# Gram products of two samples per matmul, with ScalarE taking the diagonal blocks

## What was changed

featT gets a fixed place of 32 columns a sample (27 used, the rest zero), with the samples g of two neighbouring quarters side by side. One matmul takes the 64 columns of two samples as stationary and their 2 x 26 columns as moving; of the 64 x 52 products, the two diagonal blocks are wanted. A half of a side now fills all of gram, and ScalarE copies each quarter's own columns into a new SBUF buffer (taken) before the next half may start; the triangle reads taken. The last side of all keeps products of one sample each, read by the triangle from PSUM. To make room for taken, the buffers for raw tables go from 5 to 4. In the code, half of a side is one of the two calls of products.

```diff
-        featT = [sb(f"featT{s}", [P, P * N + S]) for s in range(SIDES)]
+        featT = [sb(f"featT{s}", [P, PARTS // 2, S, 2, S]) for s in range(SIDES)]
...
-        RAW_PLACES = 5
+    RAW_PLACES = 4
...
+        def pair_grams():
+            return gram[:, :, :].rearrange("p (g s) j -> p g s j", s=2)
...
# TensorE, products(i, side, half)
-                    wait(pe, square_ready, i * SIDES + side)
+                wait(pe, gram_taken, (i * SIDES + side) * 2 + half)
                 x = featT[side]
                 for g in range(half * S // 2, (half + 1) * S // 2):
-                    for a in range(P // S):
-                        at = (a * S + g) * N
-                        last = nc.tensor.matmul(gram[a * S:(a + 1) * S, g, 0:N - 1], x[:, at:at + S],
-                                                x[:, at + 1:at + N], start=True, stop=True)
-                if half == 1:
-                    last.then_inc(gram_full, 1)
+                    for t in range(PARTS // 2):
+                                last = nc.tensor.matmul(pair_grams()[2 * t * S:2 * (t + 1) * S, g % (S // 2), :, 0:N - 1],
+                                                x[:, t, g, :, :].rearrange("p s n -> p (s n)"), x[:, t, g, :, 1:N],
+                                                start=True, stop=True)
+                last.then_inc(gram_full, 1)
...
# TensorE, once at the end, in place of products(last, 1, 0) and products(last, 1, 1)
+            def last_products(i):
...
+                for g in range(S):
+                    for a in range(PARTS):
+                        last = nc.tensor.matmul(gram[a * S:(a + 1) * S, g, 0:N - 1], featT[1][:, a // 2, g, a % 2, :],
+                                                featT[1][:, a // 2, g, a % 2, 1:N], start=True, stop=True)
...
# ScalarE: copies into featT, cold and hot
-                nc.scalar.copy(by_sample(side)[:, :, 1 + group[0]:1 + group[-1] + 1].rearrange("p b n -> p n b"),
-                               bankT[k][:, 0:len(group) * P].rearrange("p (n b) -> p n b", b=P)).then_inc(bankT_free[k], 1)
+                nc.scalar.copy(by_sample(side)[:, 1 + group[0]:1 + group[-1] + 1],
+                               bankT[k][:, 0:len(group) * P].rearrange("p (n t s g) -> p n t s g", t=PARTS // 2, s=2, g=S))\
...
+            def take_grams(i, side, half):
+                n = (i * SIDES + side) * 2 + half
+                act.wait_ge(gram_full, n + 1)
+                if half == 0:
+                    wait(act, square_ready, i * SIDES + side)
...
+                for a in range(PARTS):
+                    mine = slice(a * S, (a + 1) * S)
+                    last = nc.scalar.copy(taken[mine, half * S // 2:(half + 1) * S // 2, :],
+                                          pair_grams()[mine, :, a % 2, 0:N - 1])
+                last.then_inc(gram_taken, 1)
...
# ScalarE, step(i)
                 b = i - 1
+                take_grams(b, 1, 0)
+                take_grams(b, 1, 1)
                 copy_hot(i, 0)
...
                 copy_cold(i, 1, 1)
+                take_grams(i, 0, 0)
                 copy_cold(i, 1, 2)
+                take_grams(i, 0, 1)
                 copy_cold(i, 1, 3)
                 copy_cold(i, 1, 4)
...
# VectorE, triangle(i, side)
-                dve.wait_ge(gram_full, i * SIDES + (side + 1))
+                n = (i * SIDES + side) * 2
+                if n < 4 * STEPS - 2:
+                    dve.wait_ge(gram_taken, n + 2)
+                else:
+                    dve.wait_ge(gram_full, n + 1)
                 wait(dve, pairs_ready, i * SIDES + side)
-                nc.vector.transpose(square[:, :, :], gram[:, :, 0:N - 1].rearrange("p g j -> p j g"))\
-                  .then_inc(square_ready, 1)
+                mine = taken[:, :, :] if n < 4 * STEPS - 2 else gram[:, :, 0:N - 1]
+                nc.vector.transpose(square[:, :, :], mine.rearrange("p g j -> p j g")).then_inc(square_ready, 1)
```

More of the change, by code:

```diff
@@ L43, in dlrm_tower @@
     S = 32
+    PARTS = P // S
+    RAW_PLACES = 4
     Q = 4
@@ L127, in dlrm_tower @@
         y_col = sb("y_col", [P, STEPS, SIDES])
-        RAW_PLACES = 5
         RAW = max(max(CH) * D, H1)
-        sizes_of = {"hid1": M1 * SB, "weighed": SIDES * H2, "pairsT": C * SB, "square": (N - 1) * S}
+        sizes_of = {"hid1": M1 * SB, "weighed": SIDES * H2, "pairsT": C * SB, "square": (N - 1) * S, "taken": S * (N - 1)}
         arena = sb("arena", [P, max(RAW_PLACES * RAW, sum(sizes_of.values()))])
@@ L142, in dlrm_tower @@
         square = view["square"].rearrange("p (j i) -> p j i", i=S)
+        taken = view["taken"].rearrange("p (g j) -> p g j", j=N - 1)
         bankT = [pb(f"bankT{k}", [P, 512]) for k in range(NT)]
@@ L169, in dlrm_tower @@
         gram_full = sem("gram_full")
+        gram_taken = sem("gram_taken")
         square_ready = sem("square_ready")
@@ L188, in by_sample @@
         def by_sample(side):
-            return featT[side][:, 0:P * N].rearrange("p (b n) -> p b n", n=N)
+            return featT[side][:, :, :, :, :].rearrange("p t g s n -> p n t s g")
+        def pair_grams():
+            return gram[:, :, :].rearrange("p (g s) j -> p g s j", s=2)
         def row_no_of(h, chunks):
@@ L247, in _ @@
                 load_ids(0, lot)
-            for n in range(RAW_PLACES, HOT):
+            for n in range(RAW_PLACES + 1, HOT):
                 load_raw(n)
@@ L333, in products @@
                         pe.wait_ge(bankT_free[k], i * PER_STEP[k] + BANK[:upto + 1].count(k))
-                    wait(pe, square_ready, i * SIDES + side)
+                wait(pe, gram_taken, (i * SIDES + side) * 2 + half)
                 x = featT[side]
                 for g in range(half * S // 2, (half + 1) * S // 2):
-                    for a in range(P // S):
-                        at = (a * S + g) * N
-                        last = nc.tensor.matmul(gram[a * S:(a + 1) * S, g, 0:N - 1], x[:, at:at + S],
-                                                x[:, at + 1:at + N], start=True, stop=True)
-                if half == 1:
-                    last.then_inc(gram_full, 1)
+                    for t in range(PARTS // 2):
[4 more added lines that the diff above has]
+            def last_products(i):
+                for k in range(NT):
+                    pe.wait_ge(bankT_free[k], (i + 1) * PER_STEP[k])
+                pe.wait_ge(gram_taken, (i * SIDES + 1) * 2)
+                for g in range(S):
+                    for a in range(PARTS):
+                        last = nc.tensor.matmul(gram[a * S:(a + 1) * S, g, 0:N - 1], featT[1][:, a // 2, g, a % 2, :],
+                                                featT[1][:, a // 2, g, a % 2, 1:N], start=True, stop=True)
+                last.then_inc(gram_full, 1)
             def transpose_pairs(i, side):
@@ L462, in _ @@
             last_pairs(last, 0)
-            products(last, 1, 0)
-            products(last, 1, 1)
+            last_products(last)
             last_layer1(last, 0)
@@ L483, in copy_cold @@
                 group = GROUPS[q]
-                nc.scalar.copy(by_sample(side)[:, :, 1 + group[0]:1 + group[-1] + 1].rearrange("p b n -> p n b"),
-                               bankT[k][:, 0:len(group) * P].rearrange("p (n b) -> p n b", b=P)).then_inc(bankT_free[k], 1)
+                nc.scalar.copy(by_sample(side)[:, 1 + group[0]:1 + group[-1] + 1],
+                               bankT[k][:, 0:len(group) * P].rearrange("p (n t s g) -> p n t s g", t=PARTS // 2, s=2, g=S))\
+                  .then_inc(bankT_free[k], 1)
             def copy_hot(i, lot):
@@ L489, in copy_hot @@
                 if i and lot == 0:
-                    act.wait_ge(gram_full, i * SIDES)
+                    act.wait_ge(gram_full, i * SIDES * 2)
                 act.wait_ge(onehot_used, i * NP + LAST_PIECE[lot] + 1)
                 group, first = LOTS[lot], NC + LOTS[lot][0]
-                src = bankT[k][:, 0:len(group) * SB].rearrange("p (n s b) -> p n s b", s=SIDES, b=P)
+                src = bankT[k][:, 0:len(group) * SB].rearrange("p (n b) -> p n b", b=SB)
                 for side in range(SIDES):
-                    last = nc.scalar.copy(by_sample(side)[:, :, first:first + len(group)].rearrange("p b n -> p n b"),
-                                          src[:, :, side, :])
+                    last = nc.scalar.copy(by_sample(side)[:, first:first + len(group)],
+                                          src[:, :, side * P:(side + 1) * P]
+                                          .rearrange("p n (t s g) -> p n t s g", t=PARTS // 2, s=2, g=S))
                 last.then_inc(bankT_free[k], 1)
@@ L503, in place_dense @@
                 for side in range(SIDES):
-                    nc.scalar.copy(by_sample(side)[:, :, 0], dense_in[:, side * P:(side + 1) * P])
+                    nc.scalar.copy(by_sample(side)[:, 0], dense_in[:, side * P:(side + 1) * P]
+                                   .rearrange("p (t s g) -> p t s g", t=PARTS // 2, s=2, g=S))
```

(10 more changed lines are left out.)

## The program it belongs to

```python
combined = jnp.concatenate([dense_features[:, None, :], sparse_features], axis=1)   # 2048 x 27 x 128
interactions = jnp.einsum('bnd,bmd->bnm', combined, combined)
interactions_flat = interactions[:, _TRIU_I, _TRIU_J]                               # i < j
z = jnp.concatenate([dense_features, interactions_flat], axis=1)
h = jnp.concatenate([z, r_dense_features], axis=1)
h = jnp.maximum(h @ W_top1 + b_top1, 0.0)
h = jnp.maximum(h @ W_top2 + b_top2, 0.0)
y = h @ W_top3
```

## Where the time went without the edit

| | |
|---|---|
| time, median of 3 runs | 374.6 us (371.48 to 378.27) |
| profiled execution, its time / its span | 376.35 / 374.5 us |
| PE busy | 334.3 us (89%) |
| PEld busy | 306.3 us (82%) |
| POOL busy | 261.2 us (70%) |
| DVE busy | 222.6 us (59%) |
| ACT busy | 155.4 us (41%) |

### Profiler output for the unedited kernel

One profiled execution on the slowest core, in us unless ns is written; L12 is line 12 of the kernel. 1 busy time (PEld: TensorE's weight loads), 2 busy tenths in 40 slices (PEclk: granted clock), 3 DMA queues, 4 the chain that ended last, 5 costly groups with the idle time before them and its releaser, 6 DMA issues.

```text
span 374.5 us, 13367 instructions
## 1 busy us (share of the span) xinstructions
PE 334.3 (89%) x6048; PEld 306.3 (82%) x6048; DVE 222.6 (59%) x271; ACT 155.4 (41%) x246; POOL 261.2 (70%) x280
## 2 busy tenths in 40 slices
PE   0478887999989999999999999999999996999875
PEld 0478776998889978988899989998898875999774
DVE  3979954934669248934597448914795441950321
ACT  3376232654145443554246432643155520454321
POOL 6778777777777777777777777777777777777000
PEclk9998899999999999999999999999999996999999
DMA  6996223322324212322334213331343213111000
GB/s 236 371 367 205 78 74 110 100 79 72 72 92 115 73 49 96 107 84 63 77 112 100 63 56 106 97 92 55 71 128 83 69 50 56 49 56 49 9 4 0
DMA packets 19235, 35.81 MB, mean 96 GB/s; under 512 B 6672, under 2 KB 9104, under 8 KB 19216
## 3 DMA queue, kind: packets, MB, share of 16 engines
q0 software_dynamic: 8704, 17.84, 17.9%
q1 hardware_dynamic: 10512, 17.72, 14.7%
HBM read 35.53 MB, written 0.01 MB: 95 GB/s over the span
## 4 chain that ended last, share of the span: by engine, by line
PE 70%; POOL 11%; issue 9%; ACT 5%; DVE 2%; DMA 2%; SPq 0%; DVEq 0%
PE bankT L308 33%; PE gram L339 12%; POOL rows L286 11%; PE bankH L361 8%; PE bankT L324 6%; PE bankH L370 5%; PE bankH L359 3%; ACT featT L484 2%; ACT featT L496 2%; DVE onehot L608 2%; DMA ids_wide<-in_hot_ids 1%; PE bankT L404 1%; ACT arena L513 1%; PE bankH L397 1%; PE gram L397 1%
## 5 line engine op out<-in xcount | busy, mean ns | idle before, releaser
L286 POOL DMA_INDIRECT rows<-in_tbl,idx x272 | 260.3, 957 | 84.4 <-issue 82.0
L608 DVE TENSOR_TENSOR onehot<-ids_wide,row_no 128x2048 fp32r<-128x2048 int32 (+1 forms) x72 | 170.2, 2402 | 74.6 <-PE bankT L308 69.0
L308 PE MATMUL bankT<-onehot,table_high 128*128 128x256 f32 x608 | 157.7, 297 | 18.5 <-DVE table_low L590 14.1
L308 PE MATMUL bankT<-onehot,table_low 128*128 128x256 f32 x608 | 153.4, 290 | 1.8 <-issue 1.8
L308 PEld LDWEIGHTS bankT<-onehot,table_high 128*128 128x128 f32 x608 | 120.9, 199 | 21.3 <-issue 21.0
L308 PEld LDWEIGHTS bankT<-onehot,table_low 128*128 128x128 f32 x608 | 121.3, 199 | 0.0
L484 ACT COPY featT<-bankT 128x512 f32<-128x512 f32 (+1 forms) x80 | 83.4, 1094 | 40.7 <-PE bankT L324 40.7
L496 ACT COPY featT<-bankT 128x256 f32<-128x256 f32 (+1 forms) x80 | 43.8, 669 | 119.4 <-PE bankT L308 62.2
L339 PEld LDWEIGHTS gram<-featT 128*32 128x32 f32 x4096 | 46.4, 109 | 27.9 <-issue 24.5
L339 PE MATMUL gram<-featT 128*32 128x26 f32 x4096 | 56.2, 195 | 13.7 <-issue 8.9
L614 DVE STREAM_TRANSPOSE arena<-gram 128x832 f32<-128x832 f32 x16 | 16.8, 1047 | 60.2 <-PE gram L339 60.2
(11 more groups left out here) (39 smaller groups left out, 86.3 us busy)
## 6 DMA issues: line engine op xcount, KB each, us to landing
ids_wide<-in_hot_ids SPq DMA_DIRECT2D x32, 256.0 KB, 3.3
rows<-in_tbl,idx POOLq DMA_INDIRECT x272, 3.0
arena<-in_tbl SPq DMA_DIRECT2D x7, 512.0 KB, 6.5
arena<-in_tbl SPq DMA_DIRECT2D x2, 640.0 KB, 6.8
dense_in<-in_dense SPq DMA_DIRECT2D x8, 128.0 KB, 2.4
ids_wide<-in_hot_ids SPq DMA_DIRECT2D x8, 128.0 KB
wp<-in_w_pairs SPq DMA_DIRECT2D x1, 768.0 KB, 6.4
w2s<-in_w SPq DMA_DIRECT2D x1, 512.0 KB, 6.9
```

Source lines behind the costliest of these rows:

```text
L286: nc.gpsimd.indirect_dma_start(rows[side][:, slot, :], None, cold[slot][:, :], bass.IndirectOffsetOnAxis(ap=idx[:, i * SIDES + side, slot: ...
L308: last = nc.tensor.matmul(o, table[h][x][:, c, :], onehot[n % RING][:, at:at + SB], start=not begun, stop=c == CH[h] - 1 and x == 1, skip_ ...
L608: nc.vector.tensor_tensor(made, given, row_no_of(h0, chunks).broadcast_to(shape), ALU.is_equal)\
```

## Timing with the edit

The kernel now needs 2.2% more time.

| | before | changed |
|---|---|---|
| time, median (lowest to highest) | 376.37 us (371.48 to 378.27), 4 runs | 381.06 us (380.06 to 382.94), 4 runs |
| profiled execution, time / span | 376.35 / 374.5 us | 381.67 / 379.9 us |
| PE, DVE, ACT busy | 334.3, 222.6, 155.4 us | 343.4, 235.5, 203.5 us |
| instructions | 13367 | 9676 |

The changed kernel is slower: ratio 1.0221, 95% interval 1.0118 to 1.0324; whether by more than 2% is not settled. The kernel before was timed again beside two later sets of runs, at 373.83 and 375.25 us (19 executions each), so its median moves by some 2.5 us between sets. Ratios and intervals here are of fast executions alone, while the medians of the kernel before keep its slow ones.

The account below looks back on a forecast made before the run. GpSimd's unbroken row gathers were taken to bound the kernel, with TensorE almost level. Product savings against stalls gave -4 to 0 us before the last gathers, +2 behind: near 374 us, no change, range 369 to 383.

Parts of the forecast that it names:

- GpSimd's gathers as the floor: Row gathers issued without pause, 1.26 us each; a faster TensorE can win about 4 us, GpSimd holds the rest.
- The products: Product instructions outside the last side halved: 0.88 us a half, 3.5 us a step, or nothing if columns set the pace.
- The cost of a copy: ScalarE's four new copies of 416 elements a half: 0.6 us each, 2.4 us a half, 9.6 us a step.
- The feared growth of the copies into featT: ScalarE's 1250 ns copies grow with the 256-byte step; a way to stall TensorE 3 us more a step, 392 us.
- The stalls of a step: TensorE's next products and the triangle wait for ScalarE's copies: 1 to 1.5 us a step, about eating the saving.
- a start delay: One load buffer fewer delays the start by a few us, which TensorE makes up later.
- trail of 4 us: TensorE began the last transposes some 4 us behind the last gathered rows; a faster TensorE could win this.
- The end: In the tail the copies delay side 0's triangle and the last pair transposes: some 2 us more.

## Review

### Why the prediction of no change was wrong

The prediction was 374 us, no change; the time was 381.06 against 376.37 us, ratio 1.0221 (1.0118 to 1.0324). The main cause is the copying of the Gram blocks by ScalarE ahead of the triangle: with the paired matmuls kept and those copies left out, so that the triangle reads PSUM, where the first half's products have by then been overwritten, the kernel took 372.65 us, 8.4 us less. Within one set of runs, the kernel that leaves out only the copies of the last step's side 0, second half, took 379.2 us, and the one that leaves out all of them 6.6 us less.

**GpSimd's gathers as the floor.** Predicted: 34 gathers a step, 1.26 us each, hold the kernel near 370 us whatever TensorE saves. Right: 372.65 us without the copies, over a span of 370.2 us in its profile, with TensorE waiting for gathered rows.

**The products.** Predicted: little to half of their time is saved, up to 3.5 us a step. Wrong: the half of a side that took 1.64 to 2.02 us in a middle step takes 2.08. Clean of gaps, 128 weight loads on 32 columns took 1.18 us, 9.2 ns each; 64 on 64 columns take 1.95 us, 30.5 ns each. Half the instructions, each 3.3 times as dear: what is saved are the gaps in which the weight loads waited for nothing that the profile shows (24.5 us before, 7.2 now), and they do not quite pay for the dearer loads.
**The cost of a copy.** Predicted: 0.6 us, 2.4 us a half. Measured: 0.50 and 2.02. The feared growth of the copies into featT went the other way, from 1250 to 1118 ns.

**The stalls of a step: the step that failed.** Predicted: 1 to 1.5 us of stalls a step, which the saving of the products about pays for, and a start delay that TensorE makes up later, so that the stretch up to the last gathers changes by -4 to 0 us. The size of the stalls was right: 10.4 us of waits of the weight loads in all (5.8 us for copies, 4.6 us for one-hot pieces), 1.5 us a step, of which the length of a step shows 1.1. But there was no saving to pay for them. The step went from 41.2 to 41.85 us by the paired matmuls alone, and to 42.95 with the copies, and so passed the gathers' 42.45. That turns the argument round: while TensorE is faster than the gathers, a delay is made up; once it is slower, the 5.75 us by which it trails the gathers after step 1 stay and grow, to 8.5 us at the end. Without the copies the trail at the end was 2.1 us. That term is +5.8 us against the kernel without copies (last row transposes at 353.46 instead of 347.67). Against the profiled execution of the kernel before it is only 1.4 us, since that execution lost time late: TensorE stood 2.6 us for issue, and then the granted clock was 0.53 (311.7 to 318 us). The prediction read the resulting trail of 4 us as something to be won; in the step before, TensorE had been level with the gathers. The kernel with the new layout alone lost time in the same way at the same place of its profile (2.2 us for issue, then 0.81 over the 9 us from 309 us), so it is more than a single accident, but that every execution has it is not shown.

Part of the trail after step 1 is not due to the copies: the kernel before had 5.2 us there too, and made it up at 41.2 us a step.

**Where the stalls came from.** The prediction counted the copies on ScalarE and named the triangle, but did not follow VectorE's order past it. In one step of the changed kernel's chain of waits (the times are those of its profile) TensorE ends the products at 276.9 us; the copies, VectorE's transpose (1.86 us out of SBUF, 1.05 out of PSUM before) and the triangle follow until 281.8; only then is the next one-hot piece made, for which TensorE, done with the earlier pieces, waits up to 0.6 us until 284.07. Compared matmul by matmul, one middle step is 1.0 us longer than without copies: 0.7 us of it stand there, 0.3 us before the products of side 1. With that piece made ahead of the triangle, and nothing else changed, the kernel took 378.96 us, 2.1 us less, and part of the wait went on to the piece after it.

**The end.** Predicted: +2 us. The wait was right: the last products start 2.2 us later behind the last row transposes (4.5 us instead of 2.3). The whole stretch from there to the end of the span grew by 4.0 us (26.4 instead of 22.4). Letting the last step's triangle of side 0 read PSUM directly took the wait away: 379.2 us, 1.9 us less, and 2.5 us less with the piece made first (376.41 instead of 378.96). A further 1.7 us, an estimate from the share of the clock granted, is a fall to 0.69 (363 to 368 us), which also came, to 0.66, with that wait gone, and so is not shown to be due to it.

**What stays open.** With the piece made first and the last triangle reading PSUM, both together, the kernel took 376.41 us. The 3.8 us from there to the 372.65 us without copies were not divided by a run. The waits that the trace still shows are those of the products for copies (5.8 us) and of TensorE for one-hot pieces (2.7 us); they make the step as long as the gathers' (42.5 us against 41.85 without copies), so that a trail of 5.3 us stays to the end where 2.1 us are left without copies. How much of that trail the copies caused at the start is open. The differences of about 2 us between sets of runs are no more than the kernel before moved between them (373.83 to 376.37 us).

### What to carry to other kernels

When two engines run level, write down the pace of a step for each, and ask of every change whether their order flips: the slack of the faster one is what makes up for a slow start and for falls of the clock, here 41.2 against 42.45 us, a slack of 1.25 us, and 1.75 us of new cost a step used it up. A copy put between a producer and its consumer can cost time beyond its own place: follow the consumer's engine in order to the next thing that someone else waits for. The Trainium skill, TensorEngine Tiling (Array Packing), section Performance Considerations, warns that tiling speeds up TensorE but not the emptying of PSUM; here that emptying, with the waits behind it, cost 8.4 us while the matmul it served brought nothing clear of noise by itself.

### What the runs showed of the hardware

- The same 32 by 32 transposes of 832 columns took 1047 ns out of PSUM with a step of 32 words and 1857 ns out of SBUF with a step of 26 words, 0.97 ns more per column (810 / 832). No run here separates memory from step. The Trainium skill, Vector Engine (DVE) Microarchitecture Reference, section 5.2, states that an SBUF port keeps its full rate only while elements come in adjacent pairs of words; the slower transpose, which reads single words, agrees.
- With many small matmuls TensorE stands in gaps for which the profile shows no cause. Weight loads of the products waited 21 to 25 us for issue where there were 3840 or more of them, and 6.2 to 7.2 us where there were 1920. Without ScalarE's copies of the Gram blocks this cost nothing that shows (373.59 us with single-sample, 372.65 with paired matmuls); with the copies single-sample matmuls took 395.0 us and paired ones 381.06. That the gaps make the whole of that difference was not isolated.
- The granted clock near the end was 0.66 to 0.69, as a mean over 5 us that lay partly at 1.2 GHz, in the changed kernel, in the one whose last triangle reads PSUM, in the one with neither the paired matmuls nor the copies, and in the one with the one-hot piece made first. In the one with single-sample matmuls and the copies TensorE waited the same 3.3 us for the last pairs and had a gap of 1.7 us for issue, and the clock stayed at 1.00 (372 to 382 us). So the runs do not show what brings it on.
- Amid the kernel, from 88 to 346 us, the clock fell only in profiles of single-sample matmuls, each time behind a gap for issue among the products: 2.6 us in the kernel before (0.53 from 311.7 to 318 us), 1.9 us with the new layout and the copies (0.52 from 200 to 207 us), 1.5 and 2.2 us with the new layout alone (0.72 from 104 to 110 us, 0.81 from 309 to 318 us). The paired products had no such gap above 1.2 us there, and the clock stayed at 1.00 with the copies (85 to 346 us) and without (88 to 346 us). With one profile of each kernel this is a coincidence in time and no cause shown.
